# Routing logits of a mixture-of-experts layer: unrolled, with transposes straight from the decoder's result

### What does this kernel compute?

```python
x = _layernorm(x + _L0_xattn_ref(x, ctx_768, ...), axis=-1)     # the decoder's result
...
b, s, d = hidden_states.shape          # 8, 512, 256
x = hidden_states.reshape(b * s, d)
router_logits = x @ Wr                 # 4096 x 8
router_probs = jax.nn.softmax(router_logits, axis=-1)
expert_idx = jnp.argmax(router_probs, axis=-1)
p_max = jnp.max(router_probs, axis=-1, keepdims=True)
def expert_mlp(w1, bb1, w2, bb2):
    h = jax.nn.gelu(x @ w1 + bb1, approximate=False)
    return h @ w2 + bb2
outs = jax.vmap(expert_mlp)(W1, b1, W2, b2)
onehot = jax.nn.one_hot(expert_idx, e, dtype=x.dtype)
out = p_max * jnp.einsum('te,etd->td', onehot, outs)
```

### What does the change do?

The copy to `xw` is gone, and the transposes read the decoder's tiles. The transposed tiles have four PSUM banks, two for each parity of the sequence; ScalarE copies the first half of the channels and VectorE the second, each with its own semaphore. All logits go to one bank, and one copy takes them out at the end. The loop over the sequences is written out. The router's weights have a semaphore of their own, for which TensorE waits between the first and the second sequence's transposes; the constants are waited for after the logits.

```diff
@@ -2027,17 +2027,18 @@
         wr = sc.sb("wr", [P, KD, NE])
         before, ones = sc.sb("before", [P, P]), sc.sb("ones", [P, P])
         erow, jrow = sc.sb("erow", [P, NE]), sc.sb("jrow", [P, NTE])
-        xw, xT = sc.sb("xw", [P, 2, NC, D]), sc.sb("xT", [P, 2, KD, S])
+        xT = sc.sb("xT", [P, 2, KD, S])
         lg = sc.sb("lg", [P, NT, NE])
         oh, cnt, sca, scb, rank = [sc.sb(n, [P, NT, NE]) for n in ("oh", "cnt", "sca", "scb", "rank")]
         mx, t32 = sc.sb("mx", [P, NT]), sc.sb("t32", [P, NT])
         nt, ea, eb, start = [sc.sb(n, [P, NE]) for n in ("nt", "ea", "eb", "start")]
         ge, tf = sc.sb("ge", [P, NTE, NE]), sc.sb("tf", [P, NTE])
-        tb = [sc.ps(f"t{i}") for i in range(2)]
-        lb = [sc.ps(f"l{i}") for i in range(2)]
+        tb = [sc.ps(f"t{i}") for i in range(4)]
+        lb = sc.ps("l")
         rb, cb, ib = sc.ps("r"), sc.ps("c"), sc.ps("i")
         hot_done, slot_done = sc.sem("places_done"), sc.sem("slots_done")
-        w_in, xw_done, t_done, t_out, l_done, l_out = [sc.sem(n) for n in ("loaded", "x_copied", "turned", "turned_copied", "logits_done", "logits_copied")]
+        w_in, wr_in, t_done, l_done, l_out = [sc.sem(n) for n in ("loaded", "router_loaded", "turned", "logits_done", "logits_copied")]
+        t_out = [sc.sem(f"turned_copied{k}") for k in range(KD)]
         step, exp_done, oh_done, rank_done = [sc.sem(n) for n in ("step", "exp_done", "choice_done", "rank_done")]
 
         def seq(t, u):
@@ -2046,7 +2047,7 @@
         with nc.Block() as block:
             @block.sync
             def _(sp):
-                sp.dma_start(wr[:], d["L0_ffn_Wr"].rearrange("(k p) n -> p k n", p=P)).then_inc(w_in, 16)
+                sp.dma_start(wr[:], d["L0_ffn_Wr"].rearrange("(k p) n -> p k n", p=P)).then_inc(wr_in, 16)
                 for t, name in ((before, "c_before"), (ones, "c_ones"), (erow, "c_erow"), (jrow, "c_jrow"), (rowid, "c_rowid"), (slots, "c_slots")):
                     sp.dma_start(t[:], d[name]).then_inc(w_in, 16)
                 w2_all = keep["w2_all"][:].rearrange("p (e k f) -> p e k f", e=NE, k=EF // P)
@@ -2055,26 +2056,31 @@
 
             @block.tensor
             def _(pe):
-                pe.wait_ge(w_in, 7 * 16)
-
-                def turn(u, par, n):
-                    pe.wait_ge(xw_done, u + 1)
+                def turn(u):
                     for k in range(KD):
-                        at_least(pe, t_out, u * KD + (k - 1))
+                        at_least(pe, t_out[k], u - 1)
                         for c in range(NC):
-                            mm = nc.tensor.transpose(tb[k][:, c * P:(c + 1) * P], xw[:, par, c, k * P:(k + 1) * P], ident[:])
+                            mm = nc.tensor.transpose(tb[u % 2 * 2 + k][:, c * P:(c + 1) * P], x2_all[:, c * B + u, k * P:(k + 1) * P], ident[:])
                         mm.then_inc(t_done, 1)
 
-                def logits(u, par, n):
-                    pe.wait_ge(t_out, u * KD + KD)
-                    at_least(pe, l_out, u - 1)
+                def logits(u):
+                    for k in range(KD):
+                        pe.wait_ge(t_out[k], u + 1)
                     for c in range(NC):
+                        o = (c * B + u) * NE
                         for k in range(KD):
-                            mm = nc.tensor.matmul(lb[par][:, c * NE:(c + 1) * NE], xT[:, par, k, c * P:(c + 1) * P], wr[:, k],
+                            mm = nc.tensor.matmul(lb[:, o:o + NE], xT[:, u % 2, k, c * P:(c + 1) * P], wr[:, k],
                                                   start=(k == 0), stop=(k == KD - 1))
                     mm.then_inc(l_done, 1)
 
-                pipeline(pe, B, [(0, turn), (1, logits)])
+                for u in range(B + 1):
+                    if u < B:
+                        turn(u)
+                    if u == 0:
+                        pe.wait_ge(wr_in, 16)
+                    else:
+                        logits(u - 1)
+                pe.wait_ge(w_in, 6 * 16)
                 pe.wait_ge(oh_done, 1)
                 ohf = oh[:].rearrange("p t e -> p (t e)")
                 nc.tensor.matmul(rb[:, 0:NT * NE], before[:], ohf, start=True, stop=True)
@@ -2089,13 +2095,10 @@
 
             @block.scalar
             def _(act):
-                def logits(u, par, n):
+                for u in range(B):
+                    act.wait_ge(t_done, u * KD + 1)
                     at_least(act, l_done, u - 1)
-                    for k in range(KD):
-                        act.wait_ge(t_done, u * KD + (k + 1))
-                        nc.scalar.activation(xT[:, par, k], tb[k][:], ACT.Copy).then_inc(t_out, 1)
-
-                pipeline(act, B, [(0, logits)])
+                    nc.scalar.activation(xT[:, u % 2, 0], tb[u % 2 * 2][:], ACT.Copy).then_inc(t_out[0], 1)
                 act.wait_ge(step, 5)
                 nc.scalar.activation(lg[:], lg[:], ACT.Exp).then_inc(exp_done, 1)
 
@@ -2104,17 +2107,14 @@
                 V = nc.vector
                 TT, STT, TS = V.tensor_tensor, V.scalar_tensor_tensor, V.tensor_scalar
 
-                def copy(u, par, n):
-                    at_least(dve, t_done, u * KD - KD)
-                    V.tensor_copy(xw[:, par], seq(x2_all, u)).then_inc(xw_done, 1)
-
-                def logits(u, par, n):
-                    dve.wait_ge(l_done, u + 1)
-                    V.tensor_copy(seq(lg, u), lb[par][:, 0:NC * NE].rearrange("p (c e) -> p c e", e=NE)).then_inc(l_out, 1)
-
-                pipeline(dve, B, [(0, copy), (1, logits)])
-                dve.wait_ge(l_out, B)
-                dve.wait_ge(w_in, 7 * 16)
+                for u in range(B):
+                    dve.wait_ge(t_done, u * KD + 2)
+                    at_least(dve, l_done, u - 1)
+                    V.tensor_copy(xT[:, u % 2, 1], tb[u % 2 * 2 + 1][:]).then_inc(t_out[1], 1)
+                dve.wait_ge(l_done, B)
+                V.tensor_copy(lg[:].rearrange("p t e -> p (t e)"), lb[:, 0:NT * NE]).then_inc(l_out, 1)
+                dve.wait_ge(l_out, 1)
+                dve.wait_ge(w_in, 6 * 16)
                 ch = Chain(dve, step, 0)
                 ch(V.tensor_reduce(mx[:], lg[:], AX.X, ALU.max))
```

### Where does the old version spend its time?

The page is one execution under the profiler, slowest core; times in us unless marked ns, Lnnn a source line. Parts: engine busy times, 40 slices in busy tenths (PEclk is TensorE's granted clock), DMA queues, the critical chain, the costliest instruction groups (busy, mean ns, idle before and its releaser), DMA issues. The chain is left out here.

```text
span 2057.9 us, 29772 instructions
## 1 busy us (share of the span) xinstructions
PE 1639.2 (80%) x9361; PEld 1233.8 (60%) x9362; DVE 1417.7 (69%) x4389; ACT 799.7 (39%) x1570; POOL 399.1 (19%) x328
## 2 busy tenths in 40 slices
PE   5787444999999388885475999999989664999996
PEld 2443343999999235453333556655656364999996
DVE  5665597778986378976568788988894314466654
ACT  5555692444444244442121433344333320333331
POOL 0111103444543000000002222321222000222221
PEclk9898755788987587776677999999999855999998
DMA  7643434223221311100300000000000051666662
GB/s 184 174 114 103 164 123 144 43 43 63 47 59 28 120 41 31 31 21 21 117 3 1 1 2 12 11 12 0 11 11 11 11 179 52 214 196 196 198 191 59
DMA packets 188408, 156.45 MB, mean 76 GB/s; under 512 B 109873, under 2 KB 165364, under 8 KB 186906
## 3 DMA queue, kind: packets, MB, share of 16 engines
q1 hardware_dynamic: 180762, 133.27, 22.1%
q0 software_dynamic: 7552, 22.03, 3.8%
HBM read 123.28 MB, written 41.42 MB: 80 GB/s over the span
## 5 line engine op out<-in xcount | busy, mean ns | idle before, releaser
L2282 ACT ACTIVATE expert_hT<-expert_h_bank,expert_b1s 128x128 f32<-128x128 f32 x320 | 91.4, 369 | 191.9 <-PE expert_h_bank L2254 191.9
L2254 PE MATMUL expert_h_bank<-expert_xT,expert_w1s 128*128 128x128 f32 x1280 | 152.2, 278 | 0.0
L2254 PEld LDWEIGHTS expert_h_bank<-expert_xT,expert_w1s 128*128 128x128 f32 x1280 | 148.5, 194 | 0.6
L2266 PE MATMUL expert_o_bank<-cross_w_all,expert_hT 128*128 x640 | 144.6, 379 | 0.0
L360 DVE SCALAR_TENSOR_TENSOR qkv_conv<-qkv_pre,qkv_taps,qkv_conv 128x512 f32<-128x512 f32 x144 | 96.7, 745 | 50.7 <-ACT qkv_conv L315 50.7
L1812 POOL TENSOR_TENSOR dec_fo<-dec_fo,keep_x_all 128x1024 f32<-128x1024 f32 x8 | 21.6, 2696 | 552.1 <-ACT dec_fo L1708 552.1
L2266 PEld LDWEIGHTS expert_o_bank<-cross_w_all,expert_hT 128*128 128x128 f32 x640 | 118.6, 190 | 14.5
L1579 PE MATMUL dec_r_bank<-dec_xfT,dec_w 128*128 128x512 f32 x256 | 113.8, 603 | 6.9 <-ACT dec_xfT L1721 6.9
L1602 PE MATMUL dec_o_bank<-dec_w,dec_hid 128*128 128x256 f32 x512 | 111.9, 379 | 0.8 <-ACT dec_hid L1727 0.8
L1602 PEld LDWEIGHTS dec_o_bank<-dec_w,dec_hid 128*128 128x128 f32 x512 | 97.2, 190 | 14.8 <-ACT dec_hid L1727 1.6
L255 PE MATMUL qkv_mm_bank<-qkv_xt,qkv_w 128*128 128x512 f32 x192 | 86.7, 608 | 14.6 <-DMA qkv_xt<-in_x_T 11.6
(11 more groups left out here) (449 smaller groups left out, 4031.5 us busy)
## 6 DMA issues: line engine op xcount, KB each, us to landing
expert_w1s<-in_L_ffn_W SPq DMA_DIRECT2D x40, 1024.0 KB, 5.5
toeplitz<-in_fir_pad SPq DMA_DIRECT2D x8, 1024.0 KB, 12.7
qk_T<-qkv_act POOLq DMA_DIRECT2D x32, 256.0 KB, 5.9
long_toep<-toeplitz SPq DMA_DIRECT2D x8, 1024.0 KB, 4.9
delta_kq<-qk_T SPq DMA_DIRECT2D x32, 256.0 KB, 3.3
cross_w_all<-in_L_ffn_W SPq DMA_DIRECT2D x8, 1024.0 KB, 10.7
expert_b2s<-in_L_ffn_b SPq DMA_DIRECT2D x40, 128.0 KB, 2.9
qkv_xt<-in_x_T SPq DMA_DIRECT2D x8, 512.0 KB, 4.0
```

Of the source, the lines that this page charges most:

```text
L2254: mm = nc.tensor.matmul(hb[par][i][:, m * P:(m + 1) * P], w1s[:, slot, k, f:f + P], xT[:, par, k], start=(k == 0), stop=(k == KD - 1))
L2266: mm = nc.tensor.matmul(ob[par][:, 0:D], hT[:, par, k], w2f[:, bass.ds(e * (HT * D) + k * D, D)], start=(k == 0), stop=(k == HT - 1))
L2282: ins = nc.scalar.activation(hT[:, par, f], hb[par][i][:, m * P:(m + 1) * P], ACT.Gelu, bias=b1s[:, slot, f:f + 1])
```

### How long did it take before?

| | before |
|---|---|
| time, median of 3 runs (lowest, highest) | 2051.09 us (2039.78, 2060.89) |
| the profiled execution: its own time / its span | 2059.63 us / 2057.9 us |
| mean granted TensorE clock, share of full speed | 0.834 |
| PE / DVE / ACT / POOL busy in the span | 80% / 69% / 39% / 19% |
| routing stage, first to last of its operations | 1651.5 to 1737.8 us |

### What happened to the run time?

New time over old: 0.9949, so faster.

| | before | after |
|---|---|---|
| time, median of 20 runs each | 2050.79 us | 2040.88 us |
| lowest to highest | 2039.1 to 2067.97 us | 2030.53 to 2050.2 us |
| ratio to before (95% interval) | | 0.9949 (0.9929 to 0.9969) |
| the profiled execution: time / span | 2059.63 / 2057.9 us | 2035.44 / 2033.7 us |
| entry of the routing stage (issue of the router weights' load) | 1651.45 us | 1637.46 us |

The kernel is half a per cent faster. The spans of the two profiled executions differ by 24.2 us, but 14.0 us of that lies ahead of the routing stage, in code that the change doesn't touch: the stage is entered at 1637.46 and not at 1651.45, and the first products of the mixing stage's hidden layer had begun 13.9 us earlier already (700.6 against 714.5). From the entry on, 10.2 us are gone, 10.0 of them in the logits stretch (51.72 - 41.74).

The account below looks back on a forecast made before the run. The prediction took the routing stage's logits stretch to be on the path to the end, bounded by TensorE's own work once its waits went. Minus 4.5 to 5 and about minus 7 us, with 0.2 us for a wider copy, gave 2041 us, range 2025 to 2054.

Parts of the forecast that it names:

- the early start: Start of the routing stage: TensorE begins its transposes at about 1651.5, not 1656.53, saving 4.5 to 5 us.
- the sum of minus 9 to 11 us: Logits stretch of the routing stage: the whole forecast gain, with the DVE chain behind it moving up whole.
- The loop: Logits loop: 1.23 us of idle before the transposes, in six of the eight sequences, goes; about minus 7 us.
- One stretch at full clock takes 2 us more off: Logits stretch: one stretch at full clock, which the kernel before also had, takes 2 us more off the end near 1694.
- the other sum of the forecast: Logits stretch: TensorE's own work, eight times 5.3 us from 1651.5, ends near 1694, against 1702.95 before.
- the 5.3 us that the forecast took for a sequence: Logits loop: TensorE's work per sequence at the low clock, 1.97 us of transposes and 3.42 us of logits, evictions hidden.
- The doubt that the denser stream would hold full clock: Logits stretch: full clock held would mean 26 us in all and 24 us gone; doubted, as later dense matmuls stayed at 0.50.
- Code loading: Unrolled streams fetched while expert weights fill the DMA engines; waiting out some 18 us would give net plus 9 us, 2060 us.

### Why was the prediction right in the time, with terms that missed and cancelled?

**The cause.** The change gained 10.2 us from the stage's entry on, 10.0 of them in the logits stretch, and most of that is one wait. TensorE's transposes of a sequence waited for VectorE to copy that sequence's tiles, and VectorE could not begin the copy until TensorE had finished the logits before, because the copy of the logits stood ahead of it in VectorE's order. The kernel before with only that order changed, every copy kept, has a logits stretch of 42.77 us against 51.72, and 396.8 us from entry to end against 406.4; the whole change has 41.74 and 396.2. With the copy taken away and the loop written out, but two banks and the late start kept, the stretch is 42.62 us. So the change in order alone is worth 9.0 us; where the early start is already in (a stretch of 49.60 us), all the rest of the change takes off 7.9. This rests on the traces: timed, the kernel with the order changed had a ratio to the kernel before of 0.9971 (0.9946 to 0.9996), which would also allow a smaller share.

**The time.** 2041 us was forecast and 2040.88 measured; the sum of minus 9 to 11 us met 10.2. That the two agree to 0.1 us is luck, as the executions of one kernel scatter by 20 us; that the gain lies in the forecast's span is in part luck too, as its terms missed in opposite directions.

**The early start was put at minus 4.5 to 5 us; it is worth 1.2 to 2.1.** The start itself came nearly as forecast: transposes 0.05 us behind the entry and not 5.08. A wait of 0.57 us for the router weights was left, since the forecast let two sequences' transposes cover it and the kernel waits behind the first sequence's. But TensorE's clock did not stay as it was. All kernels whose transposes began 5.0 to 5.2 us into the stage had about 3.5 us near full clock from 9.4 us on; the kernel after, and the kernel before with the early start alone, had none. With the late start put back into the kernel after, its stretch was 42.94 us, 1.2 longer than with the early one. In the kernel before, the early start alone took off 2.1 us and not 4.3.

**The loop was put at minus 7 us; it gave 9.0 by the order alone.** The six waits for the copy add up to 7.0 us by their rows, as forecast. Some 0.9 us more is full clock that is now used: before, TensorE was busy in 2.62 us of those 3.5, and with the wait gone in all 3.5. About 1.0 us is the work itself, which is 5.19 us per sequence at the low clock with a wait behind it and 5.02 where the rows follow each other without a gap.

**"One stretch at full clock takes 2 us more off" did not come.** This is the same miss as that of the early start, seen in the other sum of the forecast, which adds up TensorE's work. The granted clock was 0.50 from the entry to the end of the stretch, although TensorE was busy without a gap for the last 31.9 us. Against that error of 2 us stand the 5.3 us that the forecast took for a sequence, where 5.02 were measured (2.2 us too much over eight). The two cancelled, which is why the end of the stretch was still met.

**The doubt that the denser stream would hold full clock was right.** Its price was not: by the forecast's own terms, transposes of 1.10 us and logits of half of 3.42, eight sequences take 22.5 us and not 26.

**Code loading was named as the way to end slower, at 2060 us.** Nothing of it shows: in the window in which the expert weights held the DMA engines at a share of 1.09, the written-out loop kept TensorE busy for 3.50 of 3.50 us.

**What decides the clock here.** With the early start kept, but the transposes of four sequences put in a row, the clock rose 6.0 us into the stage, amid transposes alone, and a second time with the second row of them; the stretch fell to 35.19 us. So an early start doesn't by itself keep the clock low: what TensorE does then counts, and in the kernel after, where transposes and logits alternate every 2 and 3.4 us, it never rose. The time counts too: the same 3.84 us of transposes, with the same logits behind them, had the clock rise when they began 5.1 us into the stage, and not when they began 0.8 us into it. "TensorE: Matmul & The Clock Gate" of the Trainium skill says in its part on PE-mode transpose that full clock doesn't engage for transposes. These fp32 transposes show otherwise, with a granted clock of 1.00 while nothing else had run on TensorE since the entry, and the measurement decides. Why the logits alternating with transposes didn't bring full clock, whether by their 8 columns or in another way, no kernel here varied, and it stays open.

### What carries over to other kernels?

When an engine waits for a copy, look first at what stands ahead of the copy in the copying engine's own order: one place in the order gave here 9.6 of the 10.2 us that direct reads, more banks, unrolled loops and an earlier start gave together. Time an early start by the work that ends last and not by when the first instruction begins, since TensorE's clock can take back most of what the start gives. Where the code ahead makes whole times scatter by 1%, compare the stretch from the stage's entry on in the profiles, and use the times to confirm it.

### What did the runs show of the hardware?

- The granted clock rose and fell at the same distances from the stage's entry, though the entries lay up to 19.9 us apart: in each of the eight profiles it had last fallen 11.1 us ahead of the entry, and in the five whose transposes began 5.0 to 5.2 us behind the entry it rose 9.3 to 9.5 us behind it. The clock is part of the schedule here, not noise.
- A TensorE that is always busy can stay at 1.2 GHz: in the kernel after it was busy for 28.40 us in a window of 28.40, at a granted clock of 0.50, with transposes of 1.95 us and logits of 3.42 us in turn. "TensorE: Matmul & The Clock Gate" of the Trainium skill describes in its Part 1 the step to full clock as what sustained work brings; this stretch did not bring it.
